# One state update moved behind the transposes of q on TensorE, and two small VectorE instructions moved to the end of their step, in a gated delta rule kernel

**Profiler page.** One profiled execution on the slowest core, in us unless ns is written; L12 is line 12 of the kernel. 1 busy time (PEld: TensorE's weight loads), 2 busy tenths in 40 slices (PEclk: granted clock), 3 DMA queues, 4 the chain that ended last, 5 costly groups with the idle time before them and its releaser, 6 DMA issues.

```text
span 2711.2 us, 71108 instructions
## 1 busy us (share of the span) xinstructions
PE 2630.7 (97%) x23972; PEld 2304.5 (85%) x23972; DVE 2242.5 (83%) x4904; ACT 2246.5 (83%) x7476; POOL 2018.6 (74%) x1823
## 2 busy tenths in 40 slices
PE   5799999999999999999999999999999999998998
PEld 4688888888888888888888888888888888886886
DVE  6788888888888888888888888888888888886453
ACT  4688888888888888888888888888888888887675
POOL 3487787777877777778778777787777877776664
PEclk8999999999999999999999999999999999998999
DMA  6222222222222222223222222222222222320010
GB/s 214 91 96 93 83 103 73 103 95 81 95 85 91 97 80 96 102 72 105 82 93 95 73 102 93 83 96 85 89 104 71 104 85 83 128 75 32 18 46 32
DMA packets 77957, 238.82 MB, mean 88 GB/s; under 512 B 8480, under 2 KB 23712, under 8 KB 61472
## 3 DMA queue, kind: packets, MB, share of 16 engines
q1 hardware_dynamic: 77600, 234.26, 24.4%
HBM read 221.12 MB, written 13.11 MB: 86 GB/s over the span
## 4 chain that ended last, share of the span: by engine, by line
PE 90%; DVE 3%; ACT 3%; issue 2%; POOL 1%; DMA 0%; SPq 0%; DVEq 0%; ACTq 0%; POOLq 0%
PE pj L1337 26%; PE pj L1492 9%; PE tr L1344 9%; PE g L1384 8%; PE st L1446 5%; PE op L1466 4%; PE op L1467 4%; PE st L1476 4%; PE st L1453 3%; PE g L1519 3%; PE bk L1405 2%; PE bk L1416 2%; PE bk L1419 2%; PE pj L1519 1%; PE bk L1436 1%
## 5 line engine op out<-in xcount | busy, mean ns | idle before, releaser
L1002 DVE SCALAR_TENSOR_TENSOR conv<-pj,cw,conv 128x511 f32<-128x511 f32 (+2 forms) x1152 | 846.9, 744 | 50.0 <-ACT conv L688 35.9
L1337 PE MATMUL pj<-xt,w_hi 128*128 128x512 f32 x2048 | 684.6, 416 | 0.0
L494 POOL TENSOR_TENSOR kq<-kq,cum 128x512 f32<-128x512 f32 x256 | 441.8, 1745 | 0.0
L1337 PE MATMUL pj<-xt,w_lo 128*128 128x512 f32 x1024 | 404.5, 395 | 0.0
L523 POOL TENSOR_TENSOR inv<-inv,x 128x512 f32<-128x512 f32 x128 | 148.6, 1161 | 334.3 <-ACT inv L747 334.3
L1337 PEld LDWEIGHTS pj<-xt,w_hi 128*128 128x128 f32 x2048 | 348.6, 190 | 46.1
L688 ACT ACTIVATE conv<-pj,cw 128x512 f32<-128x512 f32 x384 | 266.1, 693 | 119.1 <-PE pj L1337 109.1
L1079 DVE TENSOR_TENSOR y<-bk,mask 128x256 f16<-128x256 f32 x512 | 216.3, 422 | 170.0 <-PE bk L1405 163.7
L530 POOL TENSOR_TENSOR attn<-attn,part 128x512 f32<-128x512 f32 x256 | 327.4, 1279 | 0.0
L707 ACT ACTIVATE squares_out<-tr 128x128 bf16<-128x128 f32 x1024 | 273.6, 299 | 45.9 <-PE tr L1344 45.9
L1492 PE MATMUL pj<-wo,yt 128*128 128x256 f32 x1024 | 284.9, 401 | 1.5 <-DVE yt L1132 1.1
(11 more groups left out here) (265 smaller groups left out, 7884.3 us busy)
## 6 DMA issues: line engine op xcount, KB each, us to landing
xt<-xt_scratch SPq DMA_DIRECT2D x126, 1024.0 KB, 4.8
decay<-decay_scratch SPq DMA_DIRECT2D x128, 256.0 KB, 5.3
cum<-cumdecay_scratch SPq DMA_DIRECT2D x128, 256.0 KB, 5.5
w_raw<-in_w_heads SPq DMA_DIRECT2D x16, 512.0 KB, 6.9
xt_scratch<-xt SPq DMA_DIRECT2D x8, 512.0 KB, 3.8
x_in<-in_x SPq DMA_DIRECT2D x8, 512.0 KB, 4.1
out<-kq SPq DMA_DIRECT2D x16, 256.0 KB, 2.3
kq<-in_x SPq DMA_DIRECT2D x6, 512.0 KB, 5.5
```

The costliest lines, as they stand in the source:

```text
L494: last = nc.gpsimd.tensor_tensor(part, part, of(cum, p)[:, :], ALU.mult)
L1002: nc.vector.scalar_tensor_tensor(out=conv[:, i, j:SEQ], in0=pj[:, i % 2, 0:SEQ - j], scalar=cw[:, i, p // NSEQ, TAPS - 1 - j:TAPS - j], in ...
L1337: last = nc.tensor.matmul(pj[:, i % 2, :], w[:, kt, cols], x_[:, kt, :], start=(n == 0), stop=(n == 3 * KT - 1))
```

**Starting point.**

- time, median of 3 runs: 2712.16 us (2711.93 to 2714.58)
- profiled execution, its own time: 2713.0 us
- its span in the profile: 2711.2 us
- busy PE / PEld: 2630.7 us (97%) / 2304.5 us (85%)
- busy VectorE (DVE) / ScalarE (ACT) / GpSimd (POOL): 2242.5 / 2246.5 / 2018.6 us
- chain that ended last, by engine: PE 90%, DVE 3%, ACT 3%, issue 2%, POOL 1%

**Reference program.**

```python
q = _l2norm(q.reshape(b, l, H, DK))       # 16 heads, DK = DV = 128
k = _l2norm(k.reshape(b, l, H, DK))
def step(M, inp):
    q_t, k_t, v_t, b_t, g_t = inp
    M = M * jnp.exp(g_t)[..., None, None]
    Mk = jnp.einsum('bhd,bhdv->bhv', k_t, M)
    M = M + jnp.einsum('bhd,bhv->bhdv', k_t, (v_t - Mk) * b_t[..., None])
    o_t = jnp.einsum('bhd,bhdv->bhv', q_t, M)
    return (M, o_t)
_, out = jax.lax.scan(step, M0, (qs, ks_, vs, bs, gs))
out = out * rms * norm_w * jax.nn.silu(zg)
```

**Change tried.** On TensorE, `turn_q(a)` now stands between `residual(a - 2)` and `state_update(2, a - 3)`, where it stood behind the latter. On VectorE, `rhs(0, a - 2)` and `q_norm(a - 1)` leave the head of the step, where they stood between `state(0)` and `decay_qk`: the first now stands between `residual` and `rhs(3)`, the second behind `rhs(3)`. No instruction is added, removed or altered.

```diff
@@ VectorE
                 state_scale(a - 1)
                 state(0, a - 3)
-                rhs(0, a - 2)
-                q_norm(a - 1)
                 decay_qk(a - 1)
                 rhs(1, a - 3)
...
                 convolve(K, 3, a)
                 residual(a - 2)
+                rhs(0, a - 2)
                 rhs(3, a - 3)
+                q_norm(a - 1)
                 fill_low(a)
@@ TensorE
                 residual(a - 2)
+                turn_q(a)
                 state_update(2, a - 3)
-                turn_q(a)
                 project(V, a)
                 fill(3, a)
                 from_state_k(3, a - 3)
                 correction(a - 2)
```

**Forecast.** TensorE was taken to bound the kernel, with 90% of the chain. A delay of 0.18 us less what returns gave a net loss of 0.11 us per step, 14 us over 128 steps: 2726 us, range 2700 to 2744.

**Outcome.** Run time went up by 0.75%.

The changed kernel takes 2732.53 us (median, 2730.66 to 2735.44) against 2712.22 us for the kernel before: a ratio of 1.0075, 95% interval 1.0065 to 1.0086. It is 20.3 us slower, or 0.16 us for each of the 128 steps.

What follows compares the result with a forecast made beforehand.

Steps and rivals of the forecast that it cites:

- Slower, by this path: Third update ends later, delaying VectorE's state instruction and residual, so TensorE waits at the correction: 14 us slower, chance 0.60.
- the delay: VectorE's state instruction, and so the residual TensorE's correction needs, come 0.18 us or more later per step.
- what returns of it: 0.07 us per step returns: q's squares on ScalarE start earlier, the 0.17 us wait for GpSimd's inverse shrinks.
- VectorE's move, counted as nothing: Chunk 0's right side and q's norm, 1.35 us together at the step's head, get shorter; counted as nothing.
- The way to the other side: TensorE's correction has slack and the 0.17 us wait for GpSimd's inverse goes in all steps: 2690 us; faster 0.23.

**Why the prediction was right, and which terms were off.**

**The main cause.** The kernel is slower because the third state update, put behind the transposes of q, reaches VectorE later. VectorE runs its work in a fixed order, so the state instruction held up the third tap of k and the residual behind it, and TensorE's correction of the inverse waited for that residual in 127 steps, 40.4 us in all of idle weight loading. With only `turn_q` put ahead of the third state update on TensorE the kernel took 2732.27 us, like the whole change (2732.53); with VectorE's move alone it took 2711.48 us, like the kernel before (2712.22). With the whole change and the third tap of k put ahead of the state instruction it took 2714.09 us. That gives back 18.4 of the 20.3 us. So the update's place costs nearly all of its time through what stands behind the state instruction on VectorE. The order on VectorE gains nothing by itself: the kernel before with only the third tap of k put ahead of the state instruction took 2713.75 us.

**Slower, by this path: right.** The forecast said that no work is removed, that the state instruction starts late, that VectorE has no gap up to the residual, and that TensorE waits at the correction. The traces show each of these: in the step read from the changed kernel VectorE's state instruction waits 0.19 us for the update, the tap and the residual follow it without a gap, and the correction's weight load waits 0.29 us. The forecast was 2726 us, 14 us slower; measured were 20 us. That it came so near is in part luck: both terms of its sum, the delay and what returns of it, were too small, by 0.10 and 0.07 us per step, and the two misses work against each other.

**The size of the delay: too small.** The forecast took 0.18 us or more, from the times of the update and the transposes with their places exchanged. VectorE's state instruction began 0.54 us after the end of TensorE's residual (1213.50 less 1212.96) and begins 0.82 us after it now (1224.84 less 1224.02), so it is 0.28 us late. Of the 0.10 us that the sum left out, 0.03 are the step from the end of the update to the state instruction (1224.81 to 1224.84). The other 0.07 are the pair of update and transposes itself, which took 0.72 us before (1212.96 to 1213.68) and takes 0.79 us now (1224.02 to 1224.81). The transposes of q, once first, need ScalarE's silu of q at once: it ends at 1223.86 (1223.23 and 0.63), and their first weight load starts at 1223.91, just behind it. The profile lists no wait there; that the load waited is read from these two times. This wait is part of the delay, not a loss of its own: in the changed kernel with the third tap of k ahead of the state instruction the transposes still took 0.56 us, and the time was 1.0007 times that of the kernel before.

**What returns: too small as well, and mostly for another reason.** The forecast let 0.07 us of the 0.18 return, because q's squares on ScalarE would start earlier and the wait for GpSimd's inverse would shrink. Measured in the chain, 0.14 us return behind the correction: the transposes of k fell from 0.54 to 0.44 us, which the forecast did not name, and the solve of chunk 0, which needs the inverse, from 0.26 to 0.22 us. In the kernel before, the load of the transposes of k started 0.06 us behind the end of ScalarE's silu of k (1215.43 and 1215.37), so they waited for it; now it starts 0.17 us behind (1226.67 and 1226.50), and the silu is ready. The squares of q did start earlier, 0.59 instead of 0.76 us after TensorE's residual, but they are not the reason: in the kernel before with only VectorE's third tap of k and state instruction exchanged they start at 0.75 us, and the transposes of k and the solve take 0.44 and 0.22 us all the same. In that kernel the residual is 0.12 us late, the correction waits in 126 steps, and the time is 1.0011 times that of before. So about 0.14 us of lateness is free. With 0.28 us of delay and 0.14 us returned, 0.14 us per step stay, 18 us over 128 steps, of the 20.3 us measured; the other 2 us are not accounted for.

**VectorE's move, counted as nothing: right.** Chunk 0's right side fell from 0.73 to 0.34 us and q's norm from 0.62 to 0.15 us on the mean, and VectorE's busy time by 100 us; the time stayed, 2711.48 us with VectorE's move alone (1.0001). At the new place the right side fell into time that VectorE had spent waiting for the fourth chunk's state product, 0.31 us in the step read. At the old place one of the two was long beside GpSimd's scaling, as the timeline of the kernel before shows:

```profile
1201.11 1.22 POOL L461 TENSOR_TENSOR b<-b,f 128x512 f32<-128x512 f32 x1 [0.90 <-DVE f L1041]
...
1201.35 1.00 DVE L1035 SCALAR_TENSOR_TENSOR q<-k 128x4 f32<-128x4 f32 x1
```

An instruction on four columns, 0.15 us by itself, ended at 1202.35 with GpSimd's at 1202.33. In other steps the right side is the long one (1.21 us in one step, ending at 1015.26 behind a scaling that ended at 1015.11), and q's norm takes 0.15 us. The Trainium skill, "SBUF — State Buffer", section "SBUF: two separate sides", says that VectorE with two SBUF inputs and a GpSimd operation that reads SBUF share a pair of ports under an exclusive lock, and that the later one blocks fully. These rows agree: the short instruction ended only with the long one. No run here changed the scaling by itself.

**The way to the other side, priced too high.** The forecast's strongest rival took the correction to have slack, and the wait of 0.17 us for GpSimd's inverse to be worth 22 us if it went. There is slack, but only the 0.14 us above. The wait fell to 0.04 us in the whole change, and to 0.03 us in the changed kernel with the third tap of k ahead of the state instruction. Neither became faster than the kernel before: 2732.53 and 2714.09 us, against 2712.22. It is a wait of a weight load: in the kernel before the load started at 1217.81 while the gram products in front ran until 1218.04, so TensorE itself lost only the 0.04 us between 0.26 and 0.22. The Trainium skill, "TensorE: Matmul & The Clock Gate", section "Step-by-step: what each phase is for", says that the next weights load while the running product goes on; the rows here agree.

**What to carry to other kernels.**

When an instruction is put later on the busiest engine, look at who consumes it and at what stands behind that consumer in its own engine's order: here a late input to one short VectorE instruction held up two others, and the second was what TensorE needed. A wait that the profile lists for a weight load is not yet lost time; compare the products' own lengths with and without it. And a wait that is missing from the list need not be gone: it can have become too short to be listed, as in two of these kernels, where 0.11 and 0.13 us remained. Time freed on an engine that isn't on the chain, here 100 us, can be worth nothing.

**What was not expected of the hardware.**

A weight load could wait 0.18 us in nearly every step while the time was 1.0011 times that without the wait (1.0002 to 1.0021), in the kernel before with the third tap of k ahead of the state instruction, since other small waits shrank by about as much. The transposes of k and the solve behind it gave back 0.14 us in each of the four kernels in which the correction came later, whether it came 0.12 or 0.28 us later.
